# The remaining fields' sum in OR and MIX: GpSimd's adds with a row of zeros, in place of VectorE's weighted adds

## The chip, the core and the metric

The kernel runs on one core of a Trainium2 chip. The metric is device time in microseconds (us). Three runs of the kernel before took 537.21, 537.36 and 537.53 us. A core has TensorE (PE in the profile), VectorE (DVE), ScalarE (ACT), GpSimd (POOL) and SyncE (SP); each runs its own list of instructions in order, and semaphores tie the lists together.

## The reference

For 512 samples, eight table rows of 1024 floats each are gathered, one for each field. Then:

```python
t  = tanh(relu(x_not @ Wn1 + bn1) @ Wn2 + bn2)        # NOT: fields 2 and 3
iv = field_vectors.at[:, not_idx, :].set(t)
and_out = relu([iv[:,0] iv[:,2]; iv[:,1] iv[:,3]] pairs @ Wa1 + ba1) @ Wa2 + ba2   # two AND pairs
or_out  = relu([iv[:,4], iv[:,5]] @ Wo1 + bo1) @ Wo2 + bo2                         # one OR pair
remaining = 1.0 - processed                            # fields in no pair: 6 and 7
z = (and_out.sum(1) + or_out.sum(1) + einsum('bfh,f->bh', iv, remaining)) / count
h = relu([z, dense_ctx] @ W_top1 + b_top1); h = relu(h @ W_top2 + b_top2); y = h @ W_top3
```

(the three `pair` lines are shortened; the pairs are (0,1), (2,3) and (4,5)). Which fields are in pairs is an input, so the kernel decides it on the chip. What matters here is the `einsum`: the rows of the fields that are in no pair and in no NOT are summed and added to z.

## The kernel before, in words

Every product is made in three passes of 128x512 matmuls (`three`: high part by high part, high by low, low by high), lines 541 to 543. For each slice of weights, ScalarE rounds it into `w_hi` (line 726), VectorE makes the rest `w_lo` (line 896), and the same is done for activations (`x_hi`, `x_lo`; line 1122 in OR and MIX). Three slots of each (`RING = 3`) run ahead of TensorE. SyncE loads the weight slices into three slots as well.

The stages, in order: NOT1, NOT2, AND (seven products each), then OR (16 steps `W_OR + k` against Wo1), MIX (16 steps `W_MIX + k` against Wa2 and Wo2) and the top layers. A step of OR or MIX is 24 matmuls. Step k of MIX needs `w_ready` of its slice, and in even steps `x_ready`.

The remaining fields' sum lies beside OR and MIX. It has 8 fields by 4 tiles of 128 samples (`bt`), 32 items in all, field by field:

- GpSimd gathers the rows, 128 rows of 4 KB by an indirect DMA (`rem_gather`; the DMA's line is 457), into `rem_rows`. A gather of field f waits until the one before it in the same tile has been added.
- VectorE weighs and adds (`rem_add`, lines 1094 and 1098): `rem_sum = rem_rows * rem_e[f] + rem_sum`, where `rem_e` is 1 for a field that remains and 0 for the others. From OR step 4 on, two such adds follow each `split_w`.
- GpSimd stores the four tiles of `rem_sum` to memory (line 528) and loads them back in another order (line 531, semaphore `rem_back`). VectorE transposes them in MIX steps 10 to 13 (`turn_rem`, line 1111) and adds them to z (`add_rem`, line 1118).

GpSimd's list between the last gather and the store also holds the fill and loading of the dense inputs' tile (`dense_raw`, `dense_w_raw`; two memsets at lines 520 and 521, six small DMAs at lines 524 and 525, semaphore `dense_in`). ScalarE waits for all six in MIX step 8, after that step's `split_w` and `x_hi`, and then copies `tail_x` and `tail_w` (lines 853 and 854); the `split_w` of step 9 is behind them on ScalarE. VectorE's part of the tail stands in step 10.

Small arithmetic on VectorE at the start (lines 974 to 1044) works out row numbers, `rem_e` and flags; `rows_ready` counts the finished tables of row numbers, and `field_rows_i` is the one that the 32 gathers use.

Of the kernel before, what the change touches and what calls it, by code (L numbers as in the profile page):

```python
# [5 lines left out]
P = 128  # L6
# [3 lines left out]
ALU = mybir.AluOpType  # L10
# [38 lines left out]
def logic_tower(nc, dense, setup_ints, quarter_ids, table, Wn1, Wn2, Wa1, Wa2, Wo1, Wo2, Wt1, Wt2, bias_cols, out):  # L49
# [28 lines left out]
    def pair(n, i, p):  # L78
        return FIRST[n] + PRODUCTS[n].index(i) * KP[n] + p
# [85 lines left out]
    REM_FIRST = 60  # L165
    N_REM = NF * BT

    with ExitStack() as ctx:
# [65 lines left out]
        quadrant = scratch(1)  # L234
        q_ids_i = scratch(BT * Q * NF, I32).rearrange("p (t f) -> p t f", f=NF)
# [213 lines left out]
        def _(pool):  # L449
# [51 lines left out]
            pool.wait_ge(rows_ready, 4)  # L501
# [28 lines left out]
            for i in range(Q):  # L530
                pool.dma_start(
                    rem_rows[i * R:(i + 1) * R, :, :].rearrange("r t (g c) -> r t g c", g=Q),
                    rem_dram[:, :, i * (H // Q):(i + 1) * (H // Q)].rearrange("(g r) t c -> r t g c", g=Q),
                ).then_inc(rem_back, 16)
# [347 lines left out]
        def _(dve):  # L882
# [116 lines left out]
            dve.tensor_copy(field_rows_i[:, :, :], ids_f).then_inc(rows_ready, 1)  # L999
# [90 lines left out]
            def rem_add(r):  # L1090
                f, bt = divmod(r, BT)
                dve.wait_ge(rem_in[bt], 16 * (f + 1))
                if f == 0:
                    dve.tensor_scalar(rem_sum[:, bt, :], rem_rows[:, bt, :], rem_e[:, 0:1], None,
                                      ALU.mult).then_inc(rem_used, 1)
                    return
                dve.wait_ge(rem_used, r - BT + 1)
                dve.scalar_tensor_tensor(rem_sum[:, bt, :], rem_rows[:, bt, :], rem_e[:, f:f + 1],  # L1098
                                         rem_sum[:, bt, :], ALU.mult, ALU.add).then_inc(rem_used, 1)

# [24 lines left out]
            for k in range(2 * KT):  # L1125
# [11 lines left out]
                if t >= REM_FIRST:  # L1137
                    rem_add(2 * (t - REM_FIRST))
                    rem_add(2 * (t - REM_FIRST) + 1)

            for k in range(2 * KT):
# [4 lines left out]
                r = 2 * (t - REM_FIRST)  # L1146
                if r < N_REM:
                    rem_add(r)
                    rem_add(r + 1)
# [94 lines left out]
```

## Time and profile before

| | |
|---|---|
| three runs | 537.21, 537.36, 537.53 us; median 537.36 us |
| profiled execution | 537.35 us, of which the span from first to last instruction is 535.5 us |
| granted TensorE clock | 1.000 |
| PE busy | 528.9 us, 2381 matmuls |
| VectorE, ScalarE, GpSimd busy | 396.4, 229.5, 241.2 us |

Busy time of an engine is the time in which one of its instructions ran; idle time of an engine which nothing waits for costs nothing. In a timeline a row is start, length, engine, line and operation, and in brackets how long the engine was idle before and what ended it. OR runs from about 328 to 416 us of the span, MIX from 416 to 503.

### The profile page before, as it was taken

To read this page: it belongs to the slowest core of one execution; us is meant where nothing else is said; L and a number is where in the kernel's file an instruction comes from. 1 tells how busy PE (TensorE), PEld (TensorE's weight loads), DVE (VectorE), ACT (ScalarE), POOL (GpSimd) and SP (SyncE) were. 2 spreads that over 40 slices of the span, in tenths; PEclk is the share of its full clock that TensorE was granted. 3 is DMA by queue.
4 is the path that set the end of the run, shared out by engine and by line. 5 is a ranking of instruction groups with operands and counts; after the bars stand their busy time and mean duration, and the time that the engine had idled before them with its cause. 6 is when DMAs were issued, how large, how long until landed. Compare 5 with 4: busy or idle time off the path is not lost.

```text
span 535.5 us, 6124 instructions
## 1 busy us (share of the span) xinstructions
PE 528.9 (99%) x2381; PEld 437.7 (82%) x2381; DVE 396.4 (74%) x376; ACT 229.5 (43%) x253; POOL 241.2 (45%) x195
## 2 busy tenths in 40 slices
PE   8999999899999999999999999999999999999998
PEld 8888888788888888888888888888888888888885
DVE  4869799985878798755968887867873994694742
ACT  3536345564558443535354454223232623222422
POOL 5363818048425885572543857455452640000000
DMA  6996879378495887775553545879875789432200
GB/s 181 339 275 101 157 221 220 96 129 186 122 293 170 192 177 143 149 137 106 156 159 120 178 138 159 312 255 302 304 279 195 241 293 248 137 118 80 80 0 1
DMA packets 38048, 95.64 MB, mean 179 GB/s; under 512 B 4534, under 2 KB 5174, under 8 KB 38018
## 3 DMA queue, kind: packets, MB, share of 16 engines
q0 software_dynamic: 20480, 54.74, 40.7%
q1 hardware_dynamic: 17250, 40.40, 23.1%
q8 instruction: 19, 0.31, 0.2%
q10 hardware_dynamic: 288, 0.09, 0.1%
q14 instruction: 11, 0.09, 0.1%
HBM read 93.12 MB, written 2.10 MB: 178 GB/s over the span
## 4 chain that ended last, share of the span: by engine, by line
PE 93%; DVE 4%; DMA 1%; POOL 1%; ACT 1%; issue 0%; DVEq 0%; ACTq 0%
PE mm L541 31%; PE mm L542 30%; PE mm L543 30%; PE mm L552 1%; DVE acc L958 1%; POOL fld L457 1%; DMA fld<-table,rows_i 1%; DVE w_lo L896 1%; DVE x_lo L907 0%; DVE x_lo L909 0%; DMA fld<-setup_ints 0%; DVE fld L970 0%; PE mm L706 0%; DVE fld L995 0%; DVE acc L925 0%
## 5 line engine op out<-in xcount | busy, mean ns | idle before, releaser
L541 PE MATMUL mm<-x_hi,w_hi 128*128 128x512 f32 x744 | 290.2, 390 | 2.2 <-DVE acc L958 1.6
L543 PE MATMUL mm<-x_hi,w_lo 128*128 128x512 f32 x744 | 289.5, 389 | 0.0
L542 PE MATMUL mm<-x_lo,w_hi 128*128 128x512 f32 x744 | 289.5, 389 | 0.0
L541 PEld LDWEIGHTS mm<-x_hi,w_hi 128*128 128x128 f32 x744 | 139.7, 188 | 32.6 <-DVE acc L958 2.0
L543 PEld LDWEIGHTS mm<-x_hi,w_lo 128*128 128x128 f32 x744 | 139.7, 188 | 28.9
L542 PEld LDWEIGHTS mm<-x_lo,w_hi 128*128 128x128 f32 x744 | 139.7, 188 | 28.7
L457 POOL DMA_INDIRECT nat<-table,quarter_rows x96 | 130.9, 1363 | 62.0 <-DVE fld L970 34.6
L726 ACT ACTIVATE w_hi<-w_ring 128x1024 fp32r<-128x1024 f32 x69 | 73.1, 1062 | 181.1 <-PE mm L543 174.7
L896 DVE TENSOR_TENSOR w_lo<-w_ring,w_hi 128x1024 fp32r<-128x1024 f32 x69 | 84.1, 1218 | 71.8 <-ACT w_hi L726 71.8
L457 POOL DMA_INDIRECT fld<-table,field_rows_i x32 | 45.8, 1432 | 47.6 <-DVE fld L1098 34.8
L726 ACT ACTIVATE w_hi<-w_sum 128x1024 fp32r<-128x1024 f32 x24 | 25.5, 1062 | 64.0 <-PE mm L543 48.2
L970 DVE STREAM_TRANSPOSE fld<-nat 128x1024 f32<-128x1024 f32 x24 | 51.6, 2149 | 0.0
L896 DVE TENSOR_TENSOR w_lo<-w_sum,w_hi 128x1024 fp32r<-128x1024 f32 x24 | 29.2, 1215 | 27.3 <-ACT w_hi L726 27.3
L750 ACT ACTIVATE x_hi<-fld 128x1024 fp32r<-128x1024 f32 (+1 forms) x40 | 41.9, 1049 | 7.2 <-DVE fld L934 3.2
L909 DVE TENSOR_TENSOR x_lo<-fld,x_hi 128x1024 fp32r<-128x1024 f32 x30 | 36.6, 1221 | 1.6 <-ACT x_hi L750 1.4
L476 POOL DMA_DIRECT2D w_sum<-Wn x12 | 15.6, 1296 | 47.5 <-DVE w_lo L896 28.0
L1098 DVE SCALAR_TENSOR_TENSOR fld<-fld,rem_e 128x1024 f32<-128x1024 f32 x28 | 34.7, 1279 | 0.5 <-DMA fld<-table,field_rows_i 0.5
L476 POOL DMA_DIRECT2D w_sum<-Wa x12 | 15.5, 1351 | 15.5 <-DVE w_lo L896 11.2
L770 ACT ACTIVATE acc<-acc,bias 128x512 f32<-128x512 f32 x24 | 15.3, 709 | 1.4 <-DVE acc L944 1.4
L907 DVE SCALAR_TENSOR_TENSOR x_lo<-fld,x_hi 128x1024 fp32r<-128x1024 f32 x10 | 12.2, 1222 | 4.3 <-ACT x_hi L750 4.3
L457 POOL DMA_INDIRECT fld<-table,rows_i x12 | 12.5, 1038 | 6.2 <-issue 3.3
L958 DVE TENSOR_TENSOR acc<-mm,acc 128x1024 f32<-128x1024 f32 x12 | 14.1, 1222 | 1.5 <-PE mm L543 1.4
(111 smaller groups left out, 300.6 us busy)
## 6 DMA issues: line engine op xcount, KB each, us to landing
w_ring<-Wa SPq DMA_DIRECT2D x24, 512.0 KB, 4.2
w_ring<-Wo SPq DMA_DIRECT2D x24, 512.0 KB, 4.6
w_ring<-Wn SPq DMA_DIRECT2D x16, 512.0 KB, 4.7
w_sum<-Wn POOLq DMA_DIRECT2D x12, 512.0 KB, 5.8
w_sum<-Wa POOLq DMA_DIRECT2D x12, 512.0 KB, 6.1
w_ring<-Wt SPq DMA_DIRECT2D x5, 512.0 KB, 3.4
w_sum<-Wn SPq DMA_DIRECT2D x4, 512.0 KB, 6.1
w_ring<-Wn POOLq DMA_DIRECT2D x4, 512.0 KB, 10.0
```

The source lines that it names most:

```text
L457: pool.indirect_dma_start(rows, None, tab, bass.IndirectOffsetOnAxis(ap=index, axis=0)).then_inc(signal, 16)
L476: pool.dma_start(as_pair(w_sum[:, c, :]), weight_block(n, mh, kh, p), accum_op=ALU.add).then_inc(chain_added[c], 16)
L541: pe.matmul(bank, wh, xh, start=first, stop=False, skip_group_check=True)
L542: pe.matmul(bank, wh, xl, start=False, stop=False, skip_group_check=True)
L543: return pe.matmul(bank, wl, xh, start=False, stop=last, skip_group_check=True)
L726: act.activation(w_hi[:, t % RING, :], w_source(t), ACT.Copy).then_inc(w_hi_ready, 1)
L750: act.activation(flat(x_hi[:, t % RING, :, :]), src, ACT.Copy, scale=sign).then_inc(x_hi_ready, 1)
L896: dve.tensor_tensor(w_lo[:, t % RING, :], w_source(t), w_hi[:, t % RING, :].bitcast(F32), ALU.subtract).then_inc(w_ready, 1)
L909: dve.tensor_tensor(lo, src, hi, ALU.subtract).then_inc(x_ready, 1)
L958: dve.tensor_tensor(to, banks(even(NOT1) if i == REST else bank_set(NOT1, i), 2 * h, 2), to if i in (3, 4, 6) else s, ALU.add if i in (3, ...
L970: dve.transpose(to.rearrange("p k (g r) -> p g k r", g=Q), nat[:, u % 2, :].rearrange("p (g c k) -> p g k c", g=Q, k=KT)).then_inc(turned, 1)
L1098: dve.scalar_tensor_tensor(rem_sum[:, bt, :], rem_rows[:, bt, :], rem_e[:, f:f + 1], rem_sum[:, bt, :], ALU.mult, ALU.add).then_inc(rem_us ...
```

## The change

GpSimd does the adds as well as the gathers, without weights. To do without them, the table gets one more row, all zeros, at its end (`ZERO_ROW`), and the row numbers of a field that does not remain are replaced by that row's: `(id - ZERO_ROW) * rem_e + ZERO_ROW`. Field 0 is gathered straight into `rem_sum`, so there are 28 adds (`tensor_tensor` on 128x1024 floats) and no waits for the first 8 gathers. `rem_add` leaves VectorE. The store and the loads back now come straight behind the adds on GpSimd, ahead of the dense tile's memsets and DMAs. VectorE's `turn_rem` and `add_rem` move one MIX step later.

```diff
+    ZERO_ROW = table.shape[0] - 1
     N_REM = NF * BT
+    REM_TURN = (W_MIX + 11, W_MIX + 12, W_MIX + 13, W_MIX + 14)
+    REM_ADD = (W_MIX + 12, W_MIX + 13, W_MIX + 14, W_MIX + 15)
...
             def rem_gather(f, bt):
-                if f:
-                    pool.wait_ge(rem_used, (f - 1) * BT + bt + 1)
-                gather(rem_rows[:, bt, :], table, field_rows_i[:, bt, f:f + 1], rem_in[bt])
+                if f > 1:
+                    pool.wait_ge(rem_used, (f - 2) * BT + bt + 1)
+                gather((rem_rows if f else rem_sum)[:, bt, :], table, field_rows_i[:, bt, f:f + 1], rem_in[bt])
+
+            def rem_add(f, bt):
+                pool.wait_ge(rem_in[bt], 16 * (f + 1))
+                if f > 1:
+                    pool.wait_ge(rem_used, (f - 2) * BT + bt + 1)
+                pool.tensor_tensor(rem_sum[:, bt, :], rem_rows[:, bt, :], rem_sum[:, bt, :],
+                                   ALU.add).then_inc(rem_used, 1)
...
-            pool.wait_ge(rows_ready, 4)
+            pool.wait_ge(rows_ready, 3)
...
+            pool.wait_ge(rows_ready, 4)
             pool.wait_ge(used, pair(AND, 6, 3) + 1)
-            for f in range(NF):
-                for bt in range(BT):
-                    rem_gather(f, bt)
+            for r in range(2 * BT):
+                rem_gather(r // BT, r % BT)
+            for r in range(BT, N_REM):
+                rem_add(r // BT, r % BT)
+                if r >= BT + 1 and r - 1 + BT < N_REM:
+                    rem_gather((r - 1 + BT) // BT, (r - 1) % BT)
+            for bt in range(BT):
+                pool.wait_ge(rem_used, (NF - 2) * BT + bt + 1)
+                pool.dma_start(rem_dram[:, bt, :], rem_sum[:, bt, :]).then_inc(rem_stored, 16)
+            pool.wait_ge(rem_stored, 16 * BT)
+            for i in range(Q):
...
             pool.wait_ge(turned, len(UNITS))
             pool.memset(dense_raw, 1.0).then_inc(tail_filled, 1)
...
-            for bt in range(BT):
-                pool.wait_ge(rem_used, (NF - 1) * BT + bt + 1)
-                pool.dma_start(rem_dram[:, bt, :], rem_sum[:, bt, :]).then_inc(rem_stored, 16)
-            pool.wait_ge(rem_stored, 16 * BT)
...
-            dve.tensor_copy(field_rows_i[:, :, :], ids_f).then_inc(rows_ready, 1)
...
+            step(dve.tensor_scalar(rem_rows_f, ids_f, float(-ZERO_ROW), None, ALU.add))
             link(dve.tensor_tensor(rem_e[:, :], remains, no_not, ALU.mult))
+            link(dve.tensor_tensor(rem_rows_f, rem_rows_f, rem_e[:, :].unsqueeze(1).to_broadcast([P, BT, NF]), ALU.mult))
+            dve.tensor_scalar(field_rows_i[:, :, :], rem_rows_f, float(ZERO_ROW), None, ALU.add).then_inc(rows_ready, 1)
...
-            def rem_add(r):
...
-                if k in (10, 11, 12, 13):
-                    turn_rem(k - 10)
-                if k in (11, 12, 13, 14):
-                    add_rem(k - 11)
+                if t in REM_TURN:
+                    turn_rem(REM_TURN.index(t))
+                if t in REM_ADD:
+                    add_rem(REM_ADD.index(t))
...
-        "table": np.concatenate(tables).reshape(...)
+        "table": np.concatenate(tables + [np.zeros_like(tbl_0[:1])]).reshape(...)
```

GpSimd's list from the end of AND on, before (`nat` is the dense tile, `fld<-table` a gather of remaining fields' rows):

```order
L457 DMA fld<-table,field_rows_i 128x1024 [waits used]
L457 DMA fld<-table,field_rows_i 128x1024 x3
L457 DMA fld<-table,field_rows_i 128x1024 [waits rem_used] x28
L520 MEMSET nat 128x512 [waits turned]
L521 MEMSET nat 128x512
L524 DMA nat<-dense 16x512 [waits tail_filled]
L525 DMA nat<-Wt 17x512
...
L528 DMA rem_dram<-fld 128x1024 [waits rem_used] x4
L531 DMA fld<-rem_dram 32x16x256 [waits rem_stored]
```

And now:

```order
L461 DMA fld<-table,field_rows_i 128x1024 [waits used,rows_ready]
L461 DMA fld<-table,field_rows_i 128x1024 x7
L499 TENSOR_TENSOR fld<-fld 128x1024 [waits rem_in0]
L499 TENSOR_TENSOR fld<-fld 128x1024 [waits rem_in1]
L461 DMA fld<-table,field_rows_i 128x1024 [waits rem_used]
L499 TENSOR_TENSOR fld<-fld 128x1024 [waits rem_in2]
...
L536 DMA rem_dram<-fld 128x1024 [waits rem_used] x4
L539 DMA fld<-rem_dram 32x16x256 [waits rem_stored]
L539 DMA fld<-rem_dram 32x16x256 x3
L544 MEMSET nat 128x512 [waits turned]
L545 MEMSET nat 128x512
L548 DMA nat<-dense 16x512 [waits tail_filled]
```

The 28 adds now stand between the gathers, and the dense tile's instructions have moved from ahead of the store to behind the loads back.

VectorE's list in MIX steps 10 to 12, before (`tail_x`, `tail_w` are the dense tile's low parts, `STREAM_TRANSPOSE` is `turn_rem`, the 128x8x128 add `add_rem`):

```order
L1122 TENSOR_TENSOR x_lo<-acc,x_hi 128x1024 [waits x_hi_ready]
L1111 STREAM_TRANSPOSE fld<-fld 128x4x8x32 [waits rem_back]
L1158 TENSOR_TENSOR tail_x<-nat,tail_x 32x512 [waits tail_hi]
L1160 TENSOR_TENSOR tail_w<-nat,tail_w 32x512
L896 TENSOR_TENSOR w_lo<-w_ring,w_hi 128x1024 [waits w_hi_ready]
L1111 STREAM_TRANSPOSE fld<-fld 128x4x8x32 [waits rem_back]
L1118 TENSOR_TENSOR fld<-fld 128x8x128 [waits rem_turned,not_mixed]
L896 TENSOR_TENSOR w_lo<-w_ring,w_hi 128x1024 [waits w_hi_ready]
```

And now:

```order
L1128 TENSOR_TENSOR x_lo<-acc,x_hi 128x1024 [waits x_hi_ready]
L1157 TENSOR_TENSOR tail_x<-nat,tail_x 32x512 [waits tail_hi]
L1159 TENSOR_TENSOR tail_w<-nat,tail_w 32x512
L911 TENSOR_TENSOR w_lo<-w_ring,w_hi 128x1024 [waits w_hi_ready]
L1117 STREAM_TRANSPOSE fld<-fld 128x4x8x32 [waits rem_back]
L911 TENSOR_TENSOR w_lo<-w_ring,w_hi 128x1024 [waits w_hi_ready]
```

The first wait for `rem_back` has moved behind step 11's `w_lo`; the wait for the dense tile's high parts stays in step 10.

## Rows read from the trace of the kernel before

**Rows 1.** The page: busy time of the engines; the chain that ended last, by engine.
```profile
PE 528.9 (99%) x2381; PEld 437.7 (82%) x2381; DVE 396.4 (74%) x376; ACT 229.5 (43%) x253; POOL 241.2 (45%) x195
...
PE 93%; DVE 4%; DMA 1%; POOL 1%; ACT 1%; issue 0%; DVEq 0%; ACTq 0%
```

**Rows 2.** Windows: span, busy us and instructions of PE, PEld, DVE, ACT, POOL; clock; DMA.
```profile
330.00:412.00 82.00, 82.00 (x364) 67.91 (x363) 55.90 (x48) 23.48 (x26) 40.99 (x30) 1.00 0.81 276
```

**Rows 3.** Timeline of ScalarE, MIX: start us, us, what, idle before.
```profile
450.74 0.61 ACT L853 ACTIVATE tail_x<-nat 128x512 fp32r<-128x512 f32 x1
...
465.15 1.06 ACT L726 ACTIVATE w_hi<-w_ring 128x1024 fp32r<-128x1024 f32 x1 [3.43 <-PE mm L543]
```

**Rows 4.** Timeline of TensorE: its first rows of MIX steps 0 and 4.
```profile
415.78 0.47 PE L541 MATMUL mm<-x_hi,w_hi 128*128 128x512 f32 x1
...
437.66 0.47 PE L541 MATMUL mm<-x_hi,w_hi 128*128 128x512 f32 x1
```

**Rows 5.** Page, costliest groups: the gathers and VectorE's weighted adds.
```profile
L457 POOL DMA_INDIRECT fld<-table,field_rows_i x32 | 45.8, 1432 | 47.6 <-DVE fld L1098 34.8
...
L1098 DVE SCALAR_TENSOR_TENSOR fld<-fld,rem_e 128x1024 f32<-128x1024 f32 x28 | 34.7, 1279 | 0.5 <-DMA fld<-table,field_rows_i 0.5
```

**Rows 6.** Timeline of GpSimd, OR: four of its 32 gathers of remaining fields' rows.
```profile
332.40 1.97 POOL L457 DMA_INDIRECT fld<-table,field_rows_i  x1 [0.30 <-issue]
...
337.80 0.94 POOL L457 DMA_INDIRECT fld<-table,field_rows_i  x1 [0.30 <-issue]
...
377.35 1.74 POOL L457 DMA_INDIRECT fld<-table,field_rows_i  x1 [3.60 <-DVE fld L1098]
...
383.70 0.94 POOL L457 DMA_INDIRECT fld<-table,field_rows_i  x1 [0.30 <-issue]
```

**Rows 7.** Timeline of GpSimd: its arithmetic at the start, and a fill in MIX.
```profile
0.92 0.19 POOL L451 MEMSET ident<- 128x128 f32 x1
1.27 0.29 POOL L453 TENSOR_SCALAR_AFFINE_SELECT ident<-ident 128x128 f32<-128x128 f32 x1 [0.16 <-POOL ident L451]
...
426.03 0.54 POOL L521 MEMSET nat<- 128x512 f32 x1
```

**Rows 8.** Timeline of VectorE: OR, entry of MIX, first turn of the sum.
```profile
375.80 2.48 DVE L1098 SCALAR_TENSOR_TENSOR fld<-fld,rem_e 128x1024 f32<-128x1024 f32 x2
...
384.41 1.23 DVE L896 TENSOR_TENSOR w_lo<-w_ring,w_hi 128x1024 fp32r<-128x1024 f32 x1 [1.82 <-ACT w_hi L726]
...
414.45 1.22 DVE L1122 TENSOR_TENSOR x_lo<-acc,x_hi 128x1024 fp32r<-128x1024 f32 x1 [0.30 <-ACT x_hi L837]
...
463.08 2.12 DVE L1111 STREAM_TRANSPOSE fld<-fld 128x1024 f32<-128x1024 f32 x1
```

**Rows 9.** Timeline of GpSimd, MIX: dense copies, last store, loads back.
```profile
426.87 0.55 POOL L524 DMA_DIRECT2D nat<-dense  x1 [0.29 <-POOL nat L521]
...
429.99 0.52 POOL L525 DMA_DIRECT2D nat<-Wt  x1
...
433.55 0.53 POOL L528 DMA_DIRECT2D rem_dram<-fld  x1 [0.67 <-DVE fld L1098]
439.90 3.11 POOL L531 DMA_DIRECT2D fld<-rem_dram  x4 [5.82 <-DMA rem_dram<-fld]
```

**Rows 10.** DMA issues: what, queue, count, KB each, median us to landing.
```profile
rem_dram<-fld POOLq DMA_DIRECT2D x4, 512.0 KB, 5.5
...
fld<-table,field_rows_i POOLq DMA_INDIRECT x32, 6.4
...
nat<-Wt POOLq DMA_DIRECT2D x3, 34.0 KB, 2.6
```

**Rows 11.** DMA of line 531, the loads back.
```profile
DMA to landing us min/median/max: 5.7/10.3/14.6
```

**Rows 12.** Timeline of VectorE: two rows of the start.
```profile
14.76 0.17 DVE L999 CAST field_rows_i<-fld 128x32 int32<-128x32 f32 x1
...
23.11 1.22 DVE L995 COPY fld<-mm 128x1024 f32<-128x1024 f32 x1 [0.32 <-PE mm L552]
```

More of the change, by code:

```diff
@@ L162, in logic_tower @@
                        range(len(UNITS))))
-    REM_FIRST = 60
+    ZERO_ROW = table.shape[0] - 1
     N_REM = NF * BT
+    REM_TURN = (W_MIX + 11, W_MIX + 12, W_MIX + 13, W_MIX + 14)
+    REM_ADD = (W_MIX + 12, W_MIX + 13, W_MIX + 14, W_MIX + 15)
     with ExitStack() as ctx:
@@ L234, in logic_tower @@
         quadrant = scratch(1)
+        rem_rows_f = scratch(BT * NF).rearrange("p (t f) -> p t f", f=NF)
         q_ids_i = scratch(BT * Q * NF, I32).rearrange("p (t f) -> p t f", f=NF)
@@ L514, in _ @@
                     gather_quarters(turn_at[t + 2])
+            pool.wait_ge(rows_ready, 4)
             pool.wait_ge(used, pair(AND, 6, 3) + 1)
-            for f in range(NF):
-                for bt in range(BT):
-                    rem_gather(f, bt)
+            for r in range(2 * BT):
[9 more added lines that the diff above has]
+            for i in range(Q):
+                pool.dma_start(
+                    rem_rows[i * R:(i + 1) * R, :, :].rearrange("r t (g c) -> r t g c", g=Q),
+                    rem_dram[:, :, i * (H // Q):(i + 1) * (H // Q)].rearrange("(g r) t c -> r t g c", g=Q),
+                ).then_inc(rem_back, 16)
             pool.wait_ge(turned, len(UNITS))
@@ L525, in _ @@
                 pool.dma_start(dense_w_raw[at:at + ND + 1, :], Wt1[H:H + ND + 1, :]).then_inc(dense_in, 16)
-            for bt in range(BT):
-                pool.wait_ge(rem_used, (NF - 1) * BT + bt + 1)
-                pool.dma_start(rem_dram[:, bt, :], rem_sum[:, bt, :]).then_inc(rem_stored, 16)
-            pool.wait_ge(rem_stored, 16 * BT)
[L530 to L534, printed above, removed]
         @block.tensor
@@ L1088, in and_sum @@
                                       ALU.add).then_inc(and_made, 1)
-            def rem_add(r):
[L1091 to L1099, printed above, removed]
             def weight_nots(m):
@@ L1136, in _ @@
                     and_sum(1)
-                if t >= REM_FIRST:
-                    rem_add(2 * (t - REM_FIRST))
-                    rem_add(2 * (t - REM_FIRST) + 1)
             for k in range(2 * KT):
@@ L1145, in _ @@
                     split_x_plain(X_MIX + k // 2, flat(acc[:, k // KT, k % KT:k % KT + 2, :]))
[L1146 to L1149, printed above, removed]
                 if k in (2, 3, 4, 5):
                     weight_nots(k - 2)
-                if k in (10, 11, 12, 13):
-                    turn_rem(k - 10)
-                if k in (11, 12, 13, 14):
-                    add_rem(k - 11)
+                if t in REM_TURN:
+                    turn_rem(REM_TURN.index(t))
+                if t in REM_ADD:
+                    add_rem(REM_ADD.index(t))
                 if k == 10:
@@ L1226 @@
         "quarter_ids": by_run,
-        "table": np.concatenate(tables).reshape(-1, H_TILES, P).transpose(0, 2, 1).reshape(-1, H_TILES * P),
+        "table": np.concatenate(tables + [np.zeros_like(tbl_0[:1])]).reshape(-1, H_TILES, P).transpose(0, 2, 1).reshape(-1, H_TILES * P),
         "Wn1": np.reshape(L0_rec_Wn1, (2, H_TILES // 2, 2, P // 2, -1)).transpose(2, 1, 3, 0, 4).reshape(H_TILES * P, -1),
```

## The prediction

> **What bounds the kernel now.** I read the page first. TensorE is busy 99% of the span and makes 93% of the chain that ended last; VectorE makes 4% [rows 1]. Then the windows: over the 82 us of OR from 330 to 412, TensorE is busy for all 82.00, while VectorE has 55.90 and GpSimd 40.99 [rows 2]. So work taken from VectorE beside OR and MIX is worth nothing in itself. It can only give back the two places where TensorE's own row is late: 0.47 us instead of the usual 0.39 at the start of MIX step 0 (415.78) and of step 4 (437.66) [rows 4], about 0.1 us each. The question is the other one: can something that GpSimd delivers now come too late? Last I read the timelines of GpSimd, ScalarE and VectorE around MIX for who waits for GpSimd there: VectorE for `rem_back` (first turn at 463.08 [rows 8]), and ScalarE for the dense tile (copies from 450.74 [rows 3]).
>
> **Off VectorE.** 28 weighted adds of 1.28 us, 34.7 us [rows 5], and four field-0 multiplies. All lie beside a busy TensorE: gain 0 to 0.2 us.
>
> **At the start.** VectorE loses one small conversion of 0.17 us and gets three operations of the same 128x32 size [rows 12]. The next thing that matters, the copy at 23.11, comes after 0.32 us of idle time, waiting for TensorE [rows 12]. Net cost of the additions, start to start, is two times 0.17 or slightly less, against 0.32 of cover: 0 to 0.1 us. I take 0. The wait of the first quarter gathers is on the same table of row numbers as before.
>
> **On GpSimd: when is the last add done?** This is the sum that decides.
> - The gathers begin at 332.40; nothing before them changes. The first four took 332.40 to 338.74 (the fourth starts 337.80, 0.94 long) [rows 6], plus 0.3 between: 1.66 each. Eight now go without a wait: 13.3 us, to 345.7.
> - 24 more gathers stand between the adds. One takes 0.94 us when VectorE is idle (383.70, with VectorE idle 1.82 us before 384.41) and 1.74 when VectorE runs its two-input operations (377.35, against 375.80 to 378.28) [rows 6, 8]; the mean is 1.43 [rows 5]. With the 0.30 between, the bounds are 1.24 and 2.04. VectorE is less busy but not idle: I take 1.6, so 38.4 us.
> - The add on GpSimd is not in the trace. The fill costs 0.19 for 128 columns and 0.54 for 512, which is 0.92 ns a column; the select, which also reads one input, costs 0.10 more at 128 columns, 0.8 ns a column [rows 7]. For 1024 columns: 1.0 us with no cost of reading, 1.8 with one input, 2.6 with both added up. Those are the bounds. The add has two inputs, so I go to the upper half: 2.2, and 0.1 for its wait, 2.3. 28 of them are 64.4 us.
> - Landing isn't the limit: a gather lands 6.4 us after its issue [rows 10] and is used three rounds of about 3.9 us later.
> - Last add done: 345.7 + 38.4 + 64.4 = 448.5 us. Before, the last weighted add came just ahead of the last store at 433.55 [rows 9].
>
> The Trainium skill (GPSIMD Engine Reference, 3.1 Elementwise) gives 4497 ns for a `tensor_tensor` add of 2048 fp32 columns on GpSimd, against 2293 ns on VectorE. Half of it would be an estimate of 2.25 us for the add; with that alone instead of 2.3, the last add would be done at 447.1. No run here shows it yet.
>
> **From the last add to the dense tile.** Before, the dense tile was loaded ahead of the stores. Now it stands behind them and the loads back, and ScalarE's wait has stayed in MIX step 8.
> - Four stores at 0.53 each, the last issued 1.9 us after the last add. From the last store's issue to the first load back it took 439.90 − 433.55 = 6.35 us [rows 9], with a landing of 5.5 [rows 10]. So the loads back begin 8.3 us after the last add.
> - They took 3.11 us to issue [rows 9] and up to 14.6 us to land, 10.3 in the middle [rows 11]. The last was issued near 442.2, so all were back about 456.8, 16.9 after the first issue. I take 14 to 17.
> - The two fills (1.1 us) and six dense DMAs (426.87 to 430.51, 3.6 us) [rows 9] are issued meanwhile and alone land 2.6 us later [rows 10]. They come from the same queue as the loads back. If they don't wait for these, the tile is there 8.3 + 3.1 + 1.1 + 0.3 + 3.6 + 2.6 = 19.0 us after the last add; if they do, 23 to 26. I take 23.
> - The tile is there at 448.5 + 23 = 471.5 us.
>
> **When is it needed?** MIX steps start 5.47 us apart ((437.66 − 415.78) / 4), so step 9 starts at 465.0 [rows 4]. Behind the wait, ScalarE still copies two tails (0.61 each) and makes step 9's `w_hi` (1.06) [rows 3], and VectorE its `w_lo` (1.23 [rows 8]): 3.5 us. The tile must be there at 461.5. It is 10.0 us late, and behind ScalarE's wait stand all later `w_hi`, so TensorE stops before step 9 for 10.0 us. Nothing after that gives it back, since TensorE is full to the end of MIX. In terms of the last add: delay = last add − 438.5.
>
> **The turns.** The loads back are there at about 471. In its new place the first turn comes behind step 11's `w_lo`, at some 467 plus the delay of ten: not waited for. After it four turns (2.12), four adds and the splits of steps 12 to 15 fit ahead of z as before.
>
> **Entry of MIX.** The split at 414.45 ends at 415.67 [rows 8], and TensorE starts step 0 at 415.78: no slack. If a GpSimd add holds VectorE up there, by at most one add of 2.3 us, TensorE starts MIX late. This isn't added to the 10 us, as the later stop swallows it (the tile's time doesn't depend on it). Alone it would cost 0 to 2.3. The granted clock is 1.00 in the row of OR [rows 2]; what it does after a stop of ten us no row shows. If one step ran at 1.2 instead of 2.4 GHz it would be 5.5 us more; I take 0.
>
> **Sum.** The profiled execution took 537.35 us, a span of 535.5 and 1.85 around it, and is at the median of the three runs (537.36). 537.35 + 10.0 = 547.4 us.
>
> **Rivals.**
> 1. *The tile is in time* (20%). It needs the last add by 438.5 + 1, that is 28 adds within 55.4 us, 1.98 each, or faster gathers: with 1.24 each the adds may take 2.29. For it: the select row allows 1.8 for one input. Against: the second input. Then only the 0.2 us at the MIX entries comes back, and the time is 537.2 us, not slower. The decision falls at 1.98 us an add.
> 2. *GpSimd and VectorE block each other fully* (14%). The gather at 377.35 was lengthened by 0.8 us. From 346 to 448 VectorE still has some 19 `w_lo` and 10 splits of 1.23 us, four weightings of about 2, together 44 us. If half of it, 22 us, is added to GpSimd's work, and 24 × 0.36 = 8.6 of that is in the 1.6 already, the last add is at 461.9, the delay 23.4, the time 560.8 us. The Trainium skill (SBUF — State Buffer, Who interferes with whom) says that a VectorE instruction with two inputs in SBUF contends with a GpSimd one that reads SBUF, and the second to issue blocks fully. The 0.94 against 1.74 us of the gathers agrees in direction.
> 3. *Only the MIX entry* (8%). The tile is in time, but an add lies over the split at 414.45: 537.35 + 1.5 = 538.9 us.
> 4. *One row read by all* (6%). Six of eight fields now gather the same 4 KB 128 times. No row shows such a gather. If each landed in 16.5 us instead of the median of 6.4 [rows 10], with three in flight, a round would be 5.5 us: 345.7 + 28 × 5.5 = 500, a delay of 61, 599 us.
>
> **How the numbers follow.** The forecast has 52%, its own range 540 to 557 (adds of 2.0 to 2.6 us, tile 19 to 26 behind). Measurement tells 0.2%, 1.1 us, from no change. Slower by that: 52 + 14 + 6 + most of rival 3, 79%; within it: 18%; faster: 3%, for a relief that no row shows. The range reaches down to rival 1 and up to most of rival 2: 537.0 to 564.0 us.
>
> **What would show it.** GpSimd's add rows of 2.2 to 2.4 us and the last store near 449; loads back from 457; ScalarE's first long wait for a DMA ahead of `tail_x`; one TensorE gap of some ten us before MIX step 9, and none elsewhere; VectorE's turns without a wait for a DMA. The forecast is wrong if the dense copies lie before 461.5, if the gap is at a `rem_back` wait instead, or if gathers of the zero row land far later than 6.4 us.

## The result

The changed kernel takes 564.62 us, the median of four runs (560.44 to 566.81), against 537.44 us for the kernel before (four runs, 537.21 to 538.47). The ratio is 1.0492, with a 95% interval of 1.0446 to 1.0538. It is 27 us slower, where 10.0 us were forecast; the median lies just above the upper end of the stated range, 564.0 us. The profiled execution took 562.83 us, a span of 561.0, so the two traces differ by 25.5 us.

The page of the changed kernel, the rows that answer to [rows 1] and [rows 5]:

```profile
PE 535.5 (95%) x2381; PEld 441.6 (79%) x2381; DVE 400.3 (71%) x346; ACT 229.3 (41%) x253; POOL 316.5 (56%) x223
...
PE 59%; POOL 24%; DMA 6%; DVE 5%; issue 4%; ACT 1%; POOLq 0%; ACTq 0%; DVEq 0%
...
L499 POOL TENSOR_TENSOR fld<-fld 128x1024 f32<-128x1024 f32 x28 | 72.0, 2572 | 1.8 <-DMA fld<-table,field_rows_i 1.3
...
L461 POOL DMA_INDIRECT fld<-table,field_rows_i x32 | 47.3, 1480 | 6.1 <-issue 2.4
```

GpSimd now makes 24% of the chain that ended last, and DMA 6%; it was 1% each. The 28 adds take 2.572 us each, 72.0 in all. The gathers' mean is 1480 ns against 1432, and GpSimd no longer idles for 47.6 us between them, since it has its own adds to do.

The place of the loss is found by following the chain. First GpSimd's timeline (start us, us, what, idle before), answering to [rows 6] and [rows 9]:

```profile
332.96 1.99 POOL L461 DMA_INDIRECT fld<-table,field_rows_i  x1 [0.30 <-issue]
...
345.02 0.93 POOL L461 DMA_INDIRECT fld<-table,field_rows_i  x1 [0.30 <-issue]
346.71 2.40 POOL L499 TENSOR_TENSOR fld<-fld 128x1024 f32<-128x1024 f32 x1 [0.76 <-DMA fld<-table,field_rows_i]
...
450.51 9.34 POOL L499 TENSOR_TENSOR fld<-fld 128x1024 f32<-128x1024 f32 x3
459.80 2.20 POOL L536 DMA_DIRECT2D rem_dram<-fld  x4
470.47 2.93 POOL L539 DMA_DIRECT2D fld<-rem_dram  x4 [8.47 <-DMA rem_dram<-fld]
...
474.70 0.52 POOL L548 DMA_DIRECT2D nat<-dense  x1 [0.29 <-POOL nat L545]
...
477.23 0.52 POOL L549 DMA_DIRECT2D nat<-Wt  x1
```

The last three adds end at 459.8 and the four stores begin. The loads back begin at 470.47, and the last dense DMA is issued at 477.23. Then ScalarE, answering to [rows 3]:

```profile
455.31 1.04 ACT L864 ACTIVATE x_hi<-acc 128x1024 fp32r<-128x1024 f32 x1
484.30 0.63 ACT L868 ACTIVATE tail_x<-nat 128x512 fp32r<-128x512 f32 x1 [27.95 <-DMA nat<-Wt]
484.83 0.61 ACT L869 ACTIVATE tail_w<-nat 128x512 fp32r<-128x512 f32 x1
485.36 1.99 ACT L741 ACTIVATE w_hi<-w_ring 128x1024 fp32r<-128x1024 f32 x2
```

It waited 27.95 us for the dense tile (the DMA row is `nat<-Wt`), with all later `w_hi` behind it. And TensorE, answering to [rows 4]: the rows of its three stops from step 4 of MIX on, and the row behind the last:

```profile
441.55 0.47 PE L556 MATMUL mm<-x_hi,w_hi 128*128 128x512 f32 x1 [2.63 <-DVE x_lo L1128]
...
457.77 0.47 PE L556 MATMUL mm<-x_hi,w_hi 128*128 128x512 f32 x1 [3.46 <-DVE x_lo L1128]
...
487.71 0.79 PE L556 MATMUL mm<-x_hi,w_hi 128*128 128x512 f32 x1 [11.75 <-DVE w_lo L911]
488.30 0.63 PE L557 MATMUL mm<-x_lo,w_hi 128*128 128x512 f32 x1
```

Step 9 starts at 487.71 after a stop of 11.75 us. The row behind it, 0.63 us long where 0.39 is usual, shows the slower clock. The windows (span, busy us and count of PE, PEld, DVE, ACT, POOL; granted clock; DMA share; GB/s) give it for the whole stretch:

```profile
478.00:488.00 10.00, 0.29 (x1) 0.29 (x2) 1.57 (x2) 3.70 (x5) 0.00 (x0) 0.58 0.48 94
488.00:494.00 6.00, 6.00 (x16) 4.68 (x16) 5.91 (x6) 1.24 (x2) 0.00 (x0) 0.56 0.64 188
494.00:500.00 6.00, 6.00 (x29) 4.93 (x28) 3.48 (x4) 2.01 (x2) 0.00 (x0) 1.00 0.26 96
```

At 0.56 most of 488 to 494 ran at 1.2 GHz, the lower of the two levels, after ten us in which TensorE had next to nothing to do (0.29 us busy in 478 to 488).

Two more stops stand ahead of it, 2.63 us before step 4 and 3.46 before step 6, released by VectorE's `x_lo`. So TensorE was already some 11 us late, with the slower clock behind each, when it came to the wait for the dense tile (476.0 instead of 465.0). VectorE's timeline shows why:

```profile
346.91 3.27 DVE L911 TENSOR_TENSOR w_lo<-w_ring,w_hi 128x1024 fp32r<-128x1024 f32 x1 [3.00 <-ACT w_hi L741]
...
357.79 3.79 DVE L911 TENSOR_TENSOR w_lo<-w_ring,w_hi 128x1024 fp32r<-128x1024 f32 x1 [3.08 <-ACT w_hi L741]
...
425.07 2.88 DVE L1109 TENSOR_SCALAR fld<-fld,rem_t 128x1024 f32<-128x1024 f32 x1
...
432.54 0.74 DVE L1109 TENSOR_SCALAR fld<-fld,rem_t 128x1024 f32<-128x1024 f32 x1
...
454.24 3.38 DVE L1128 TENSOR_TENSOR x_lo<-acc,x_hi 128x1024 fp32r<-128x1024 f32 x1
```

A split of 1.2 us takes 3.3 to 3.8 us, and a weighting of 0.74 takes 2.88, although it reads only one 128x1024 input. Each of these long rows lies over an add of GpSimd: the first starts at 346.91, 0.2 us after the add at 346.71, and ends 1.1 us after that add does, which is nearly a split's own length.

### The profile page after: what moved, and what is told of

Its sections match the earlier page's. It is cut to its first block, busy times and chain, and to the rows that moved or that the text cites. A ratio compares the mean times of both kernels' runs of the same rounds, so it can differ in the third digit from the quotient of the medians.

```text
span 561.0 us, 6119 instructions
## 1 busy us (share of the span) xinstructions
PE 535.5 (95%) x2381; PEld 441.6 (79%) x2381; DVE 400.3 (71%) x346; ACT 229.3 (41%) x253; POOL 316.5 (56%) x223
## 4 chain that ended last, share of the span: by engine, by line
PE 59%; POOL 24%; DMA 6%; DVE 5%; issue 4%; ACT 1%; POOLq 0%; ACTq 0%; DVEq 0%
PE mm L556 19%; PE mm L558 19%; PE mm L557 19%; POOL fld L499 12%; POOL fld L461 8%; POOL nat L461 2%; DMA fld<-table,rows_i 2%; DMA rem_dram<-fld 2%; DMA fld<-table,field_rows_i 1%; DMA nat<-Wt 1%; DVE fld L985 1%; DVE w_lo L911 1%; PE mm L567 1%; DVE acc L973 1%; POOL fld L539 1%
## 5 line engine op out<-in xcount | busy, mean ns | idle before, releaser
L556 PEld LDWEIGHTS mm<-x_hi,w_hi 128*128 128x128 f32 x744 | 141.0, 190 | 52.4 <-DVE w_lo L911 12.2
L911 DVE TENSOR_TENSOR w_lo<-w_ring,w_hi 128x1024 fp32r<-128x1024 f32 x69 | 108.1, 1570 | 94.1 <-ACT w_hi L741 94.0
L461 POOL DMA_INDIRECT nat<-table,quarter_rows x96 | 133.4, 1390 | 63.2 <-DVE fld L985 35.8
L557 PEld LDWEIGHTS mm<-x_lo,w_hi 128*128 128x128 f32 x744 | 141.2, 190 | 29.3
L741 ACT ACTIVATE w_hi<-w_ring 128x1024 fp32r<-128x1024 f32 x69 | 73.0, 1061 | 178.6 <-PE mm L558 175.3
L499 POOL TENSOR_TENSOR fld<-fld 128x1024 f32<-128x1024 f32 x28 | 72.0, 2572 | 1.8 <-DMA fld<-table,field_rows_i 1.3
L741 ACT ACTIVATE w_hi<-w_sum 128x1024 fp32r<-128x1024 f32 x24 | 25.5, 1061 | 64.2 <-PE mm L558 48.1
L461 POOL DMA_INDIRECT fld<-table,field_rows_i x32 | 47.3, 1480 | 6.1 <-issue 2.4
L765 ACT ACTIVATE x_hi<-fld 128x1024 fp32r<-128x1024 f32 (+1 forms) x40 | 41.9, 1048 | 7.8 <-DVE fld L949 3.1
L480 POOL DMA_DIRECT2D w_sum<-Wn x12 | 15.5, 1295 | 47.2 <-DVE w_lo L911 26.6
L480 POOL DMA_DIRECT2D w_sum<-Wa x12 | 15.6, 1444 | 12.6 <-DVE w_lo L911 8.3
L922 DVE SCALAR_TENSOR_TENSOR x_lo<-fld,x_hi 128x1024 fp32r<-128x1024 f32 x10 | 12.2, 1221 | 4.3 <-ACT x_hi L765 4.3
L765 ACT ACTIVATE x_hi<-acc 128x1024 fp32r<-128x1024 f32 x14 | 14.6, 1046 | 0.1
```

What stands on the lines that cost most here:

```text
L461: pool.indirect_dma_start(rows, None, tab, bass.IndirectOffsetOnAxis(ap=index, axis=0)).then_inc(signal, 16)
L480: pool.dma_start(as_pair(w_sum[:, c, :]), weight_block(n, mh, kh, p), accum_op=ALU.add).then_inc(chain_added[c], 16)
L499: pool.tensor_tensor(rem_sum[:, bt, :], rem_rows[:, bt, :], rem_sum[:, bt, :], ALU.add).then_inc(rem_used, 1)
L556: pe.matmul(bank, wh, xh, start=first, stop=False, skip_group_check=True)
L557: pe.matmul(bank, wh, xl, start=False, stop=False, skip_group_check=True)
L741: act.activation(w_hi[:, t % RING, :], w_source(t), ACT.Copy).then_inc(w_hi_ready, 1)
```

## The experiments

Two theories stand at the start. **T**: the late dense tile is everything. **V**: GpSimd's adds hold up VectorE's operations with two inputs in SBUF, and this stops TensorE by itself. A third, **B**, stands in the expectation of the first run: the loads back are the next thing that is late. Each ratio below is to runs of the kernel before that were made alongside, with its 95% interval.

**1. The dense tile ahead of the adds.**

```diff
             for r in range(2 * BT):
                 rem_gather(r // BT, r % BT)
+            pool.wait_ge(turned, len(UNITS))
+            pool.memset(dense_raw, 1.0).then_inc(tail_filled, 1)
...
-            pool.wait_ge(turned, len(UNITS))
-            pool.memset(dense_raw, 1.0).then_inc(tail_filled, 1)
...
```

The whole block of the dense tile moves, with its second fill and its six DMAs, from behind the loads back to ahead of the first add.

> The changed kernel with one part undone: the dense tile's two fills and six DMAs stand on GpSimd between the first eight gathers and the adds, instead of behind the loads back. Theory T+V (two costs): the wait of ScalarE for the tile (27.9 us in the changed kernel, TensorE stopped 11.75 us before MIX step 9) goes wholly, but VectorE's splits stay held up by GpSimd's adds, so that the stops before MIX steps 4 and 6 (2.6 and 3.5 us), the slower clock behind them (about 2 us each) and 1.1 us at the start and entry of MIX remain; the loads back are all there about 485, just in time for the first turn: 548 us, 545 to 552. Theory T alone (the late tile was everything): 538 us. Theory B (the loads back are the next thing that is late): 555 us or more, with a long VectorE wait for a DMA ahead of the first turn.

Measured: 553.69 us, ratio 1.0331 (1.0293 to 1.0370). 11 of 27 us came back. ScalarE doesn't wait any more, but VectorE does, in its first turn:

```profile
476.25 1.23 DVE L911 TENSOR_TENSOR w_lo<-w_ring,w_hi 128x1024 fp32r<-128x1024 f32 x1 [1.65 <-ACT w_hi L741]
490.57 2.06 DVE L1117 STREAM_TRANSPOSE fld<-fld 128x1024 f32<-128x1024 f32 x1 [13.10 <-DMA fld<-rem_dram]
492.56 1.18 DVE L911 TENSOR_TENSOR w_lo<-w_ring,w_hi 128x1024 fp32r<-128x1024 f32 x1
493.67 1.21 DVE L1128 TENSOR_TENSOR x_lo<-acc,x_hi 128x1024 fp32r<-128x1024 f32 x1
```

The loads back landed at 490.57, 23.8 us after the last add (466.75), and not at 485. That add is 7 us later than in the changed kernel: the gathers began 2.0 us later (335.00 against 332.96), and the dense block takes 4.4 us on GpSimd ahead of the adds. TensorE waits for `x_lo` of step 12 and starts it at 495.02. Both T+V (545 to 552 us) and T alone (538) missed. The long wait that B names is there, but the median lies below its 555 us or more. VectorE came to its first turn at 477.5. In the changed kernel the last load back was issued at 472.5 and landed at most 10.6 us later, by 483.1, against 484.30 for the tile: the two late things come at nearly the same time, so removing one shows the other.

**2. Adds of one column.** The same order as the changed kernel; only `0:1` of the 1024 columns is added, so the sum is left out.

```diff
-                pool.tensor_tensor(rem_sum[:, bt, :], rem_rows[:, bt, :], rem_sum[:, bt, :],
+                pool.tensor_tensor(rem_sum[:, bt, 0:1], rem_rows[:, bt, 0:1], rem_sum[:, bt, 0:1],
```

> The changed kernel in its own order, but each of the 28 adds on GpSimd takes only the first of its 1024 columns; the rest of the remaining fields' sum is left out. All gathers, stores, loads back and dense copies stay. If the length of the adds (2.57 us each) is the cause of both costs: the last add near 395, the tile there long before step 9, no VectorE split longer than 1.3 us, 537.4 to 538.2 us (0 to 0.6 from the start). If it is the order of GpSimd's list or the gathers of the zero row: above 540.

Measured: 537.70 us, ratio 1.0012 (0.9999 to 1.0026), at most 0.3% from before.

```profile
L911 DVE TENSOR_TENSOR w_lo<-w_ring,w_hi 128x1024 fp32r<-128x1024 f32 x69 | 84.0, 1218 | 103.9 <-ACT w_hi L741 103.8
...
L461 POOL DMA_INDIRECT fld<-table,field_rows_i x32 | 33.9, 1061 | 6.4 <-issue 2.4 <-POOL fld L499 1.4
```

VectorE's `w_lo` is back at 1218 ns (1570 in the changed kernel), and the gathers are down to 1061 ns. So GpSimd's order, its DMAs and the zero row's gathers cost 0.3% together at most; the rest of the 27 us comes from the adds' length. (The last add ended at 410, not at 395: with nothing between them, the adds waited 26.1 us for gathers to land.)

**3. Adds of 768 columns**, a quarter left out, in the order of the changed kernel (`0:768` in the same place).

> The changed kernel in its own order, with the adds on GpSimd over 768 of the 1024 columns; a quarter of the remaining fields' sum is left out. By the adds alone (2.31 us) and those of one column (0.19 us), 256 columns are 0.53 us, 28 of them 14.9 us. Theory T (the last add sets the dense tile and that sets MIX step 9): the last add ends near 445, the tile lands near 469.5 and step 9 starts near 473 instead of 487.7, time 562.8 minus 15 = 548, 545 to 551. Theory V alone (VectorE's held-up splits set the time): each stop shrinks in proportion, 558 us or more.

Measured: 548.95 us, ratio 1.0205 (1.0186 to 1.0224).

```profile
440.48 7.23 POOL L499 TENSOR_TENSOR fld<-fld 128x768 f32<-128x768 f32 x3
447.63 2.20 POOL L536 DMA_DIRECT2D rem_dram<-fld  x4
...
464.03 0.53 POOL L549 DMA_DIRECT2D nat<-Wt  x1
```

The last add ended 12.2 us earlier than with all columns (447.6 against 459.8), TensorE's step 9 began 12.6 us earlier (475.16 against 487.71), and the span was 12.4 us shorter. One for one, as T says: in this order the last add sets the time. The stops before steps 4 and 6 were not there; the one before step 9 was 7.39 us. The last add ended at 447.6 and not at the 445 of the expectation, and the time is within its 545 to 551 us.

**4. GpSimd and VectorE measured against each other**, behind the last matmul: four adds and four gathers on GpSimd, in three parts: with VectorE idle, then twice beside 16 VectorE subtractions.

```diff
+            for ph in range(3):
+                pool.wait_ge(probe_d, ph + 1)
+                for bt in range(BT):
+                    pool.tensor_tensor(rem_sum[:, bt, :], rem_rows[:, bt, :], rem_sum[:, bt, :],
+                                       ALU.add).then_inc(probe_w, 1)
+                for bt in range(BT):
...
+                    gather(rem_rows[:, bt, :], table, field_rows_i[:, bt, (0 if ph % 2 else 6):(0 if ph % 2 else 6) + 1], probe_in)
...
+            for i in range(16):
...
+                dve.tensor_tensor(flat(acc[:, 0, i % 4 * 2:i % 4 * 2 + 2, :]), flat(acc[:, 1, 0:2, :]),
+                                  flat(acc[:, 1, 2:4, :]), ALU.subtract).then_inc(probe_x, 1)
...
+            for i in range(16):
...
+                dve.tensor_tensor(flat(acc[:, 0, i % 4 * 2:i % 4 * 2 + 2, :]), banks(1, 0, 2),
+                                  flat(acc[:, 1, 2:4, :]), ALU.subtract).then_inc(probe_x, 1)
```

The subtractions of the second part have both inputs in SBUF (`acc`), those of the third have one in PSUM (`mm`, read as `banks(1, 0, 2)`). The gathers of the second part read the row of zeros, those of the other two a remaining field's rows.

> The changed kernel with three measurements behind its last matmul, which are not part of the computation; its time as a whole says nothing. In each, GpSimd does four adds of 128x1024 and then four gathers. First with VectorE idle and a remaining field's rows; second beside 16 VectorE subtractions with both inputs in SBUF, and the zero row; third beside 16 VectorE subtractions with one input in PSUM, and a remaining field's rows. Theory (the shared path is claimed by the one who starts first, and the other waits): adds alone 2.2 to 2.4 us and VectorE's 1.2; in the second, VectorE's subtractions that meet an add take 1.2 plus up to 2.4 us and the adds up to 1.2 more; in the third both as alone. Rival (both only share bandwidth): in the second every op is longer by the same share, none blocked for an add's length. Rival (my 2.57 us is the add's own length, no contention): 2.5 us or more in all three.

```profile
560.81 9.22 POOL L559 TENSOR_TENSOR fld<-fld 128x1024 f32<-128x1024 f32 x4 [80.95 <-DVE rem_t L1219]
...
574.07 0.94 POOL L466 DMA_INDIRECT fld<-table,field_rows_i  x1 [0.30 <-issue]
579.87 0.10 POOL L565 MEMSET one_by_count<- 128x1 f32 x1 [4.86 <-DMA fld<-table,field_rows_i]
580.17 13.09 POOL L559 TENSOR_TENSOR fld<-fld 128x1024 f32<-128x1024 f32 x4 [0.21 <-DVE rem_t L1221]
593.41 1.76 POOL L466 DMA_INDIRECT fld<-table,field_rows_i  x1
...
600.01 1.95 POOL L466 DMA_INDIRECT fld<-table,field_rows_i  x1 [0.30 <-issue]
606.09 0.10 POOL L565 MEMSET one_by_count<- 128x1 f32 x1 [4.13 <-DMA fld<-table,field_rows_i]
606.93 9.27 POOL L559 TENSOR_TENSOR fld<-fld 128x1024 f32<-128x1024 f32 x4 [0.75 <-DVE rem_t L1228]
616.34 0.96 POOL L466 DMA_INDIRECT fld<-table,field_rows_i  x1
```
```profile
581.14 25.68 DVE L1225 TENSOR_TENSOR acc<-acc 128x1024 f32<-128x1024 f32 x15
...
606.77 0.06 DVE L1228 MEMSET rem_t<- 128x1 f32 x1
607.90 17.04 DVE L1231 TENSOR_TENSOR acc<-mm,acc 128x1024 f32<-128x1024 f32 x15
```

GpSimd's four adds take 9.22 us alone (2.31 each), 13.09 beside VectorE operations with two SBUF inputs (3.27 each), and 9.27 beside those with an input in PSUM. Its gathers are issued in 0.94 to 1.05, 1.76 to 1.97, and 0.94 to 0.96. That the second part gathers the row of zeros is not the reason: in the kernel before, without that row, an issue took 0.94 us beside an idle VectorE and 1.74 beside a busy one [rows 6]. VectorE's 15 take 25.68 us (1.71 each) and 17.04 (1.14 each).

So the adds are as short as forecast when alone. Both sides grow when VectorE reads both inputs from SBUF, and neither does when one of them is in PSUM. The Trainium skill (SBUF — State Buffer, Who interferes with whom) says that a VectorE instruction with two SBUF inputs contends with a GpSimd one that reads SBUF; the trace agrees. The issue of an indirect gather, whose row numbers lie in SBUF, grows too, by 0.8 to 1.0 us. Two inputs are not the whole condition: the weighting of one input above went from 0.74 to 2.88 us beside an add. The rival of 2.5 us alone falls. This part has only sums of several operations; that the blocked one waits out the other's operation, and not that both run at a shared rate, is read from single rows of the changed kernel (the split at 346.91 ends 1.1 us after the add).

**5. V by itself.** The dense tile ahead, and no turns, no adds to z, no wait of z: nothing waits for GpSimd's late results; the sum isn't in z.

```diff
-                if t in REM_TURN:
-                    turn_rem(REM_TURN.index(t))
-                if t in REM_ADD:
-                    add_rem(REM_ADD.index(t))
...
-                    dve.wait_ge(rem_mixed, BT)
```

> The kernel with the dense tile ahead of the adds, and also without the turns of the sum, its adds to z and z's wait for them; the remaining fields' sum is left out of z. Nothing then waits for GpSimd's late results, but its 28 adds still run beside VectorE through MIX step 8. What is left over the time before is theory V alone: stops at the entry of MIX and before steps 4 to 6 of 1.7 + 0.9 + 1.6 + 3.1 = 7.3 us as in the run with the dense tile ahead, and about 2 to 3 us of slower clock behind them: 546 to 549 us. Rival (without the late results there is no real cost, the stops are taken up by slack): 538 to 540.

Measured: 546.15 us, ratio 1.0147 (1.0120 to 1.0173). The stops are those expected:

```profile
419.98 0.47 PE L556 MATMUL mm<-x_hi,w_hi 128*128 128x512 f32 x1 [1.67 <-issue]
...
442.96 0.47 PE L556 MATMUL mm<-x_hi,w_hi 128*128 128x512 f32 x1 [0.93 <-DVE x_lo L1128]
...
450.33 0.50 PE L556 MATMUL mm<-x_hi,w_hi 128*128 128x512 f32 x1 [1.65 <-DVE w_lo L911]
...
459.20 0.76 PE L556 MATMUL mm<-x_hi,w_hi 128*128 128x512 f32 x1 [3.10 <-DVE x_lo L1128]
```

V is real: with nothing later to swallow it the kernel is 8.6 us slower than before. In this is what the start arithmetic costs, up to 1.2 us (experiment 7). The profiled run was the longest of the four (549.66 us): its span is 12.3 us over that of before, and 2.5 of these were there ahead of the stop that ends at 419.98.

**6. The same, with VectorE's weightings of the NOT fields moved.**

```diff
-                if k in (2, 3, 4, 5):
-                    weight_nots(k - 2)
+                if k in (9, 10, 11, 12):
+                    weight_nots(k - 9)
```

> The kernel without turns again, with VectorE's four weightings of the NOT fields (two operations each) moved from MIX steps 2 to 5 to steps 9 to 12, where GpSimd's adds are about to be over; the sum is left out of z as there. Theory (VectorE stops TensorE because these weightings and the splits both meet GpSimd's adds in steps 2 to 6): the stops before steps 4 to 6 go, the one at the entry of MIX stays: 538.5 to 541 us. Rival (the splits alone, met by the adds, are enough to stop TensorE): within 2 us of the run without turns.

Measured: 541.40 us, ratio 1.0082 (1.0065 to 1.0099), 4.8 us less than in 5 and 0.4 above the expected range. TensorE was busy for all of MIX from 419 to 500, and only the stop at its entry (1.66 us) was left. So it is the weightings and the splits together that are too much for VectorE once GpSimd adds beside them. The profiled run (span 537.7) was the shortest of the four; why the median stands 1.8 us above it isn't shown.

**7. The row of zeros alone**, in the kernel before: VectorE still weighs and adds; only the table's last row and the start arithmetic of the change are in.

> The kernel before with one part of the change alone: the row of zeros and the start arithmetic that points fields which do not remain at it; VectorE still does the weighted adds and all orders are those of before. It shows two things: whether 24 gathers of one row read by all are slower (landing 6.4 us median before), and what the start arithmetic costs (TensorE's first rows were 0.6 us later in the changed kernel, of which 0.2 came with a DMA). Theory: landing 5.5 to 7 us, time 537.4 to 538.1. Rival (one row read by all): landing above 10 us, time above 540. Rival for the start: 0.3 to 0.6 us slower by the setup chain alone.

Measured: 538.53 us, ratio 1.0026 (1.0015 to 1.0036), a little above the expected range.

```profile
DMA to landing us min/median/max: 4.4/6.3/8.1
```

VectorE's last small operation of the start, in the kernel before, and then here with the copy behind it:

```profile
22.62 0.17 DVE L1044 SCALAR_TENSOR_TENSOR mix_bias<-bias 128x8 f32<-128x8 f32 x1 [0.15 <-DVE rem_t L1041]
```
```profile
23.07 0.17 DVE L1049 SCALAR_TENSOR_TENSOR mix_bias<-bias 128x8 f32<-128x8 f32 x1 [0.15 <-DVE rem_t L1046]
23.16 1.22 DVE L998 COPY fld<-mm 128x1024 f32<-128x1024 f32 x1
```

A gather lands in 6.3 us in the middle, 8.1 at most, as before the change (6.4 [rows 10]): 24 gathers that all read one row aren't slower. VectorE's last small operation starts 0.45 us later, and the copy of [rows 12] has no idle time before it any more: the cover of 0.32 us is used up, and the copy starts 0.05 us later. In seven of the ten runs the granted clock was 0.997 instead of 1.000.

**8. The row numbers out of the start's chain**, the zero row kept and VectorE adding: the three small operations stand in VectorE's item 7 of the products.

> The kernel before with the row of zeros, VectorE doing the weighted adds, as in the run with the zero row alone (1.0026 of before), but with the three small operations that make the row numbers moved from the start's chain to VectorE's item 7 of the products, long before GpSimd needs them. Theory (the 0.3 us of extra start arithmetic lengthens a stop of TensorE and with it the slower clock, granted 0.997 instead of 1.000 in most of those runs): the ratio to before falls to 1.000 (0.999 to 1.001) and the clock is 1.000. Rival (the gathers of the zero row themselves cost 0.2%): 1.002 or more stays.

Measured: 538.03 us, ratio 1.0012 (1.0001 to 1.0022), between the two theories, and the interval overlaps that of 7. The granted clock was 1.000 in all twelve runs, as the theory has it. The time doesn't settle them alone; the next two pairs say more.

**9. No adds at all: the gathers accumulate.** Those of field 0 stay plain, and the dense tile stands ahead of the stores again, as before the change.

```diff
-                gather((rem_rows if f else rem_sum)[:, bt, :], table, field_rows_i[:, bt, f:f + 1], rem_in[bt])
...
+                pool.wait_ge(rem_in[bt], 16 * f)
+                pool.indirect_dma_start(rem_sum[:, bt, :], None, table,
+                                        bass.IndirectOffsetOnAxis(ap=field_rows_i[:, bt, f:f + 1], axis=0),
+                                        compute_op=ALU.add).then_inc(rem_in[bt], 16)
```

> A version with no adds on any engine: the gathers of fields 1 to 7 accumulate into the sum in the DMA itself, each waiting until the one before in its tile has landed, and the dense tile stands ahead of the stores as before the change. The result is complete. VectorE is then rid of all 32 weighted adds, and GpSimd makes no arithmetic. Theory (TensorE bounds; VectorE's relief is worth at most 0.2 us, the start arithmetic costs up to 1): 537.2 to 538.6 us. Rival (the relief of VectorE is worth something that the trace of before doesn't show): under 536.2. Rival (accumulating gathers are much slower than plain ones, landing over 12 us): the last lands after 445 and the loads back are late, above 540.

Measured: 537.69 us, ratio 1.0009 (0.9992 to 1.0026). In the median over all 32 gathers one lands 12.6 us after its issue, twice the 6.4 of [rows 10], and still in time. The landing that the second rival names (over 12 us) is there, but its time above 540 isn't:

```profile
DMA to landing us min/median/max: 5.4/12.6/15.0
```

With the row numbers moved as in 8:

> The version with accumulating gathers, and with the three small operations for the row numbers moved out of the start's chain to VectorE's item 7, so that neither cost of the change is left. The result is complete. Theory: TensorE's own work bounds it, ratio to before 0.999 to 1.001, and nothing that VectorE is rid of beside OR and MIX makes it faster. Rival (VectorE's relief counts): below 0.998.

Measured: 536.74 us, ratio 0.9982 (0.9968 to 0.9996), between the theory (0.999 to 1.001) and its rival (below 0.998). Both were run again:

> The version with accumulating gathers once more, on the same chip as the next, to tell what the start arithmetic costs there. It was 1.0009 (0.9992 to 1.0026). If the arithmetic in the start's chain costs something: 1.000 to 1.002 and 0.001 or more above the next; if not, both alike.

> The version with accumulating gathers and late row numbers once more. It was 0.9982 (0.9968 to 0.9996), the only one below before. If that was real: 0.997 to 0.9995 again; if it was chance of one chip's runs: 0.9995 to 1.0015.

Measured: 1.0005 (0.9990 to 1.0019) and 0.9986 (0.9974 to 0.9997), both as expected if the arithmetic costs something and the gain is real. Twice the ratio of the version with late row numbers was lower than the other's, by 0.0027 and 0.0019, and twice it was just below 1. That version leaves nothing out. In medians it is below the kernel before by 0.6 and 0.5 us (536.74 against 537.38, 536.82 against 537.30), a gain that both intervals only just keep clear of nothing. In its profiled runs TensorE is busy for all of 330 to 412 and 416 to 503 us, and a gain of that size is more than the 0.2 us that [rows 4] leave. Where the rest comes from isn't settled.

## Why the prediction was wrong

The mechanism was the forecast one: the last add is late, the dense tile behind it is late, ScalarE's wait in step 8 holds `w_hi` of step 9, and TensorE stops there. Its terms against the changed kernel's trace:

- **When is the last add done?** Forecast 448.5, measured 459.8: the step that failed, by 11.3 us. The start was 0.6 later (332.96) and the eight gathers 0.3 shorter. The adds took 72.0 us instead of 64.4, +7.6. The gathers between them and their waits took 41.9 instead of 38.4, +3.5. Alone an add takes 2.31 us (experiment 4), so its own length was right. What was mis-sized is what lies beside it: VectorE's two-input splits make an add 2.57 in the mean, and a gather with the gaps around it 1.75 (41.9 / 24), where 1.6 was taken as half-way relief from VectorE's former adds. There was no such relief. A split that an add has held up runs into the gap behind it, where the gather is issued: in the changed kernel an add ends at 377.59, the `x_lo` split that started at 375.25 ends at 378.67, and the gather at 377.74 takes 1.76 us instead of 0.94. Rival 2 named the blocking and priced it at 560.8 us, the nearest of all the cases, with a chance of 14%.
- **From the last add to the dense tile.** Forecast 23, measured 484.30 − 459.8 = 24.5. The copies land in 7.5 us instead of 2.6 [rows 10], which fits the choice that they wait behind the loads back. That the sum comes out so near is partly luck: the loads back began 10.7 us after the last add and not 8.3, and the tile was there 13.8 us behind that and not 14.7.
- **When is it needed?** From tile to step 9 3.5 us was forecast, and 3.41 measured.
- **The granted clock.** "I take 0" failed: 25.5 − (487.71 − 465.0) = 2.8 us. At 0.43 us a matmul instead of 0.23, some 12 ran slowly behind the stop. The 5.5 us that it gave for one whole slow step was more than was needed.
- **Entry of MIX.** A split was held up there, as feared: `w_lo` at 413.51 took 2.14 us beside an add. TensorE stopped for 0.38 us (1.66 in experiments 5 and 6, within the 0 to 2.3), and the late tile swallowed it, as said. But "none elsewhere" failed: the weightings in steps 2 to 5 met the adds as well, and 11 us of lateness at step 9 went unseen under the tile's. Experiment 5 gives 8.6 us for it by itself, the start arithmetic included. The prediction had looked at the one place without slack, and not at VectorE's load at the start of MIX, where it was busy for 25.4 of 28 us even before (412 to 440 us of the span).
- **The turns.** Not waited for, as forecast, but only because the tile stopped everything for longer. The loads back were there by 483.1 instead of about 471; in experiment 1, without the tile's stop, VectorE came to the first turn at 477.5 and waited 13.1 us.
- **At the start.** 0 to 0.1 us was forecast; 0.26% (1.2 us in medians, 538.53 against 537.29) was measured with the zero row alone, though part of this isn't explained. The arithmetic was sized too small: 0.45 us in VectorE's rows instead of at most 0.34, which is more than the cover of 0.32. The copy behind it starts only 0.05 us later, so the rows show less than the medians.
- **Off VectorE.** A gain of 0 to 0.2 us: with no adds on any engine the median was 0.5 and 0.6 us below that of before (experiment 9, with the late row numbers), and with the row numbers left in the start's chain not below it at all.
- **One row read by all** (rival 4) fell in experiment 7. **GpSimd and VectorE block each other** (rival 2) is the one that came about: the last add at 461.9 was its figure, and 459.8 was measured.

Added up over the 10.0 us forecast: 11.3 (last add) + 1.5 (tile) − 0.1 + 2.8 (clock) = 15.5, which is the 25.5 us of the traces.

## What to carry to other kernels

Work moved from VectorE to GpSimd doesn't run beside VectorE for free. Here an add of 2.31 us took 2.57 in the mean and a split of 1.2 up to 3.8, where both read two inputs from SBUF. So price the adds, the gathers' issue, and VectorE's own deadline work together over the whole stretch. Look in the order of GpSimd's list for small things that somebody waits for (here the dense tile) and keep them ahead of a long sum. When two results of one chain are late, undoing one shows only the distance to the other. Let the gather accumulate instead if the engines are full and a landing of some 13 us is still in time.

## What the runs showed of the hardware

- An add of 128x1024 f32 takes 2.31 us on GpSimd alone, and 3.27 beside VectorE operations that read two inputs from SBUF; beside those that read PSUM it stays at 2.32 (experiment 4). Half of the figure that the Trainium skill (GPSIMD Engine Reference, 3.1 Elementwise) gives for an add of 2048 columns is an estimate of 2.25 us for the add alone; the trace agrees with 2.31.
- A VectorE weighting that reads one 128x1024 input takes 0.74 us, and 2.88 beside an add of GpSimd (changed kernel).
- The issue of an indirect gather takes 0.94 to 1.05 us with VectorE idle, and 1.76 to 1.97 beside VectorE operations with two SBUF inputs (experiment 4).
- Where 24 of 32 gathers have all 128 partitions read one 4 KB row, they land as before (6.3 us in the middle, 8.1 at most, against 6.4; experiment 7).
- Where 28 of 32 gathers accumulate, they land in 12.6 to 13.0 us in the middle, against 6.3 for plain ones (experiment 9).
- After its three stops of 2.63, 3.46 and 11.75 us in the changed kernel TensorE ran some 8, 8 and 12 matmuls at 1.2 GHz, 0.43 us apart where 0.23 is usual; after a stop of 2.63 us the slow ones began only at the fourth matmul behind it, and after one of 3.46 us at the seventh.
